# Attention product of a linear-attention layer in two column groups of 64

**Trace summary.** The page is one execution under the profiler, slowest core; times in us unless marked ns, Lnnn a source line. Parts: engine busy times, 40 slices in busy tenths (PEclk is TensorE's granted clock), DMA queues, the critical chain, the costliest instruction groups (busy, mean ns, idle before and its releaser), DMA issues.

```text
span 808.6 us, 13671 instructions
## 1 busy us (share of the span) xinstructions
PE 783.3 (97%) x4761; PEld 406.6 (50%) x4761; DVE 715.2 (88%) x1392; ACT 493.6 (61%) x1168; POOL 399.4 (49%) x401
## 2 busy tenths in 40 slices
PE   6999898999999999999999999999999999999986
PEld 5445444454545545454555545455554545555452
DVE  5798999989898898989989898998889899898995
ACT  4478575675847566584746659474766847472651
POOL 1273955454535446453545546344554544354642
PEclk9999999999999999999999999999999999999999
DMA  8846857767668776756768676775868576483635
GB/s 316 287 83 127 183 100 183 139 143 167 121 163 158 169 150 146 163 115 177 147 167 156 159 142 131 168 146 161 152 170 142 138 160 135 118 157 92 123 61 157
DMA packets 292558, 122.72 MB, mean 152 GB/s; under 512 B 267820, under 2 KB 268536, under 8 KB 292488
## 3 DMA queue, kind: packets, MB, share of 16 engines
q1 hardware_dynamic: 292352, 121.74, 67.2%
q10 hardware_dynamic: 136, 0.10, 0.1%
HBM read 38.90 MB, written 16.84 MB: 69 GB/s over the span
## 4 chain that ended last, share of the span: by engine, by line
PE 82%; DVE 11%; ACT 3%; issue 2%; DMA 1%; POOL 1%; POOLq 0%; DVEq 0%; ACTq 0%; SPq 0%
PE bank L1213 78%; ACT q L602 1%; PE bank L1290 1%; DVE yhat L920 1%; DVE v_lo L905 1%; DVE y_stats L980 1%; DVE yhat L975 1%; PE bank L1245 1%; DMA hT<-xh_split 1%; DVE x_stats L722 1%; DVE yhat L913 1%; DVE kT L887 1%; PE bank L1238 0%; PE bank L1301 0%; DVE v L900 0%
## 5 line engine op out<-in xcount | busy, mean ns | idle before, releaser
L1213 PE MATMUL bank<-wo_hi,hT 128*128 128x512 f16 x512 | 156.3, 380 | 3.7 <-DMA hT<-xh_split 2.8
L1213 PE MATMUL bank<-wv_hi,xT 128*128 128x512 f16 x512 | 155.9, 381 | 3.4 <-DVE yhat L975 3.4
L1213 PE MATMUL bank<-wq_hi,xT 128*128 128x512 f16 x512 | 155.2, 379 | 0.6 <-DVE v L900 0.5
L582 ACT ACTIVATE kT<-kT,k_bias 128x512 f32<-128x512 f32 x64 | 45.6, 713 | 167.7 <-DVE k_bias L896 167.7
L415 POOL TENSOR_TENSOR kq_split<-kT,kq_split 128x512 f16<-128x512 f32 x64 | 81.1, 1275 | 131.7 <-ACT kq_split L589 131.5
L1213 PE MATMUL bank<-xT,wk_hi 128*128 128x512 f16 x480 | 143.3, 380 | 0.0
L602 ACT ACTIVATE q<-q,q_bias 128x64 f32<-128x64 f32 x512 | 128.7, 333 | 23.8 <-DVE q_bias L935 23.4
L419 POOL TENSOR_TENSOR kq_split<-q,kq_split 128x512 f16<-128x512 f32 x64 | 74.2, 1159 | 113.0 <-ACT kq_split L606 113.0
L411 POOL TENSOR_TENSOR xh_split<-h,xh_split 128x512 f16<-128x512 f32 x63 | 78.9, 1262 | 58.6 <-ACT xh_split L577 58.6
L1213 PE MATMUL bank<-wv_lo,xT 128*128 128x512 f16 x256 | 97.5, 381 | 0.0
L1213 PE MATMUL bank<-wo_lo,hT 128*128 128x512 f16 x256 | 97.3, 380 | 0.0
(11 more groups left out here) (180 smaller groups left out, 1501.6 us busy)
## 6 DMA issues: line engine op xcount, KB each, us to landing
xin<-in_x SPq DMA_DIRECT2D x15, 1024.0 KB, 5.4
out<-xin SPq DMA_DIRECT2D x15, 1024.0 KB, 5.0
mod_all<-mod_rows_scratch SPq DMA_DIRECT2D x16, 512.0 KB, 4.1
mask_raw<-in_mask_BxSx_fk SPq DMA_DIRECT2D x16, 256.0 KB, 5.6
xin<-in_L_cond_W_emb SPq DMA_DIRECT2D x2, 1024.0 KB, 14.4
xin<-in_x SPq DMA_DIRECT2D x4, 256.0 KB, 3.9
h<-in_L_cond_Wk SPq DMA_DIRECT2D x4, 256.0 KB, 5.8
q<-in_L_cond_Wv SPq DMA_DIRECT2D x1, 1024.0 KB, 8.2
```

What stands on the lines that cost most here:

```text
L582: nc.scalar.activation(kT[:, f, :], kT[:, f, :], ACT.Exp, bias=k_bias[:, f:f + 1], accum_out=k_sum[:, f:f + 1]).then_inc(kexp_ready, 1)
L1213: last = nc.tensor.matmul(dst, left, right, start=(n == 0), stop=(n == len(pairs) - 1))
```

**Starting point.**

| what | value |
|---|---|
| time, median of 3 runs | 808.98 us (808.13 to 809.22) |
| time of the profiled execution | 810.41 us |
| span of its profile | 808.6 us |
| TensorE matmul busy | 783.3 us (97%), 4761 instructions |
| VectorE busy | 715.2 us (88%) |
| ScalarE busy | 493.6 us (61%) |
| GpSimd busy | 399.4 us (49%) |
| chain of waits that ended last | PE 82%, DVE 11%, ACT 3%, issue 2% |
| mean granted TensorE clock | 0.994 of full |

**Computes.**

```python
q = softmax(q.reshape(b, t, h, dh), axis=-1)
k = softmax(k.reshape(b, t, h, dh), axis=1)
v = ((xn @ Wv + bv) * src_mask).reshape(b, t, h, dh)
att = einsum('bnhd,bnhl->bhdl', k, v)          # 64 x 64 for each head
y = einsum('bnhd,bhdl->bnhl', q, att).reshape(b, t, d)
hh = _ln(y, ln2_w, ln2_b) * (1.0 + scale) + shift
out = x + silu(hh) @ W_out + b_out
```

**Modification.** The attention product of one block of features becomes, for each head, matmuls with 64 columns of k as weights, at column position 0 or 64 of the array. v's high and low part lie side by side, so one matmul streams 64 columns of each; each of k's two parts is multiplied with both, so the product of the two low parts is now part of the sum. VectorE adds the two halves in a reduction and then scales them.

```diff
-        v_hi, v_lo = sb("v_hi", [P, NT, D], F16), sb("v_lo", [P, NT, D], F16)
-        att = sb("att", [P, NF, DH])
+        v_split = sb("v_split", [P, NT, 2, D], F16)
+        att_sum, att = sb("att_sum", [P, NF, DH]), sb("att", [P, NF, DH])
...
             def attention_out(i):
                 dve.wait_ge(kinv_ready, i + 1)
                 dve.wait_ge(att_done, i + 1)
-                pairs = ATT_BANK[:].rearrange("p (f c) -> p f c", f=NF)
-                for e in range(2):
-                    lanes = slice(e * DH, (e + 1) * DH)
-                    nc.vector.tensor_tensor(att[lanes, :, :], pairs[lanes, :, lanes],
-                                            k_inv[lanes, :].unsqueeze(2).to_broadcast([DH, NF, DH]), ALU.mult).then_inc(att_ready, 1)
+                nc.vector.tensor_reduce(att_sum[:], ATT_BANK[:].rearrange("p (f a c) -> p f c a", f=NF, a=2), AX.X,
+                                        ALU.add).then_inc(attsum_ready, 1)
+                dve.wait_ge(attsum_ready, i + 1)
+                nc.vector.tensor_tensor(att[:], att_sum[:], k_inv[:].unsqueeze(2).to_broadcast([P, NF, DH]), ALU.mult).then_inc(att_ready, 1)
...
                 for f in range(NF):
-                    cols = slice(f * P, (f + 1) * P)
-                    last = product(ATT_BANK[:, cols], split_pairs(
-                        NT, lambda b: k[:, f, HI, b, :], lambda b: k[:, f, LO, b, :],
-                        lambda b: v_hi[:, b, cols], lambda b: v_lo[:, b, cols]))
+                    for b in range(NT):
+                        for part in (HI, LO):
+                            for e in range(2):
+                                head, lanes = f * P + e * DH, slice(e * DH, (e + 1) * DH)
+                                last = nc.tensor.matmul(
+                                    ATT_BANK[lanes, f * P:(f + 1) * P].rearrange("p (a c) -> p a c", a=2), k[:, f, part, b, lanes],
+                                    v_split[:, b, :, head:head + DH], start=(b == 0 and part == HI),
+                                    stop=(b == NT - 1 and part == LO), tile_position=(0, e * DH))
                 last.then_inc(att_done, 1)
...
             def out_product(j, t, banks):
                 if j == 0 and t == 0:
                     pe.wait_ge(wolo_ready, NF)
                 if t == 3 and j + 1 < B:
-                    pe.wait_ge(att_ready, 2 * (j + 2))
+                    pe.wait_ge(attsum_ready, j + 2)
```

More of the change, by code:

```diff
@@ L197, in attention_kernel @@
             sem(n) for n in ("v_ready", "vlo_ready", "xlo_ready", "x0lo_ready", "xplo_ready"))
-        att_ready, attlo_ready = sem("att_ready"), sem("attlo_ready")
+        attsum_ready, att_ready, attlo_ready = sem("attsum_ready"), sem("att_ready"), sem("attlo_ready")
         y_ready, ystat_ready, ymv_ready = (sem(n) for n in ("y_ready", "ystat_ready", "ymv_ready"))
@@ L592, in v_high @@
                 act.wait_ge(v_ready, NT * i + t + 1)
-                nc.scalar.activation(v_hi[:, t, :], v[:, t, :], ACT.Copy,
+                nc.scalar.activation(v_split[:, t, HI, :], v[:, t, :], ACT.Copy,
                                      scale=mask_col[:, NT * i + t:NT * i + t + 1]).then_inc(vhi_ready, 1)
@@ L612, in att_high @@
             def att_high(i):
-                act.wait_ge(att_ready, 2 * i + 2)
+                act.wait_ge(att_ready, i + 1)
                 for e in range(2):
@@ L904, in v_low @@
                 dve.wait_ge(vhi_ready, NT * i + t + 1)
-                nc.vector.scalar_tensor_tensor(out=v_lo[:, t, :], in0=v[:, t, :], scalar=mask_col[:, NT * i + t:NT * i + t + 1],
-                                               in1=v_hi[:, t, :], op0=ALU.mult, op1=ALU.subtract).then_inc(vlo_ready, 1)
+                nc.vector.scalar_tensor_tensor(out=v_split[:, t, LO, :], in0=v[:, t, :], scalar=mask_col[:, NT * i + t:NT * i + t + 1],
+                                               in1=v_split[:, t, HI, :], op0=ALU.mult, op1=ALU.subtract).then_inc(vlo_ready, 1)
             def centred(j, t):
@@ L1316, in k_products @@
                         else:
-                            pe.wait_ge(att_ready, 2)
+                            pe.wait_ge(attsum_ready, 1)
                     if i >= 2:
```

**After the run.** Faster: a run takes 0.87% less time than it did.

The changed kernel takes 801.85 us (801.26 to 802.76, 4 runs), the kernel before on the same chip 809.1 us (808.13 to 809.24). The ratio is 0.9913, with a 95% interval of 0.9897 to 0.9929: 7.2 us less. The forecast was 803.7 us, between 797 and 817 us.

A forecast was written before the change was run, and what follows sets the result against it. The prediction took TensorE to bound the kernel, busy for 97% of the span. From 808.98 us it took 5.6 us saved on TensorE and added 0.3 us for VectorE: 803.7 us, between 797 and 817 us.

The forecast's parts named there:

- this mechanism: Attention product on TensorE: two column groups run side by side, so a batch needs 32 times 56 ns, 0.9 us less.
- Its way to the slower side: Attention product: loads and issue hold 64 matmuls at 56 ns, 3.56 us a batch, about 827 us; slower had chance 0.32.
- 64 ns for a pair: Attention product: allowance in case 64-wide loads are not hidden; 2.05 us a batch, a gain of 0.6 us.
- 0.25 us a batch: TensorE around the attention product: cost of changing from full array to column groups and back, 0.25 us.
- 0.35 us saved in a batch: Attention product: gain of 0.6 us less 0.25 us for changing mode leaves 0.35 us.
- multiplied by 16: All 16 batches: TensorE's cost is paid once for each, so 0.35 us times 16 gives 5.6 us.
- VectorE's extra work: After the attention product: two 421 ns multiplies become a reduction near 686 ns and one multiply, 0.3 us more a batch.
- its cost into the last batch: Last batch: TensorE waits for VectorE's result, so 0.3 us lies on the path; free while TensorE has queued work.

**Why the time fell by 7 us, and which terms of the forecast were off.**

The main cause: two column groups of TensorE's array stream at the same time. The changed kernel starts two 64-wide matmuls 3 to 4 ns apart and the next two 56 ns after the first two, where the full-width ones started singly every 56 ns. The 64 starts of one attention product, in 32 pairs, so lie within 1.76 us, where the 48 starts before took 2.62 us. With the very same instructions, but all of one head ahead of all of the other, the starts fell back to 56 ns apart, and the kernel took 821.9 us instead of 802.1 us, slower than before the change (809.7 us beside it). In these traces half the width alone makes nothing faster; only the neighbour in the other group does. The forecast had this mechanism right. Its way to the slower side was that loads and issue hold each of 64 matmuls at 56 ns, for about 827 us. The 56 ns for each came once the order was taken away, but not by loads or issue: where the matmuls of one group streamed 64 columns, that group's starts came as close as 29 ns with as many loads. A lone group needs 56 ns for 128 columns, as the full array does.

The Trainium skill, "TensorE: Matmul & The Clock Gate", section "Part 3: Packing small matmuls — row/col tiling", gives about 4 ns for each further tile on top of the length of one matmul. The 3 to 4 ns between the two starts of a pair agree.

What lay between the mechanism and the time:

- The forecast took 64 ns for a pair, as an allowance for loads and issue. Measured were 56 ns, just the distance between two full-width matmuls of 128 columns. Issue and loads did not show: when half of the pairs streamed 64 columns instead of 128, the steps behind those pairs fell to 29 ns with the number of matmuls and loads unchanged.
- For going from the full array to groups and back the forecast took 0.25 us a batch; 0.2 us is what was measured: from the start of the last q matmul to the start of the first output matmul behind the attention product it takes 2.22 us, of which 0.22 us are an ordinary step and 1.79 us the 32 pairs. The Trainium skill, "TensorEngine Tiling (Array Packing)", section "Key Properties", says that a change of tiling mode drains the engine. The traces show a delay that fits this, 0.31 us ahead of the first grouped matmul instead of 0.22 us, but not the drain itself: the record of the full-width matmul ahead lasts 0.38 us, so that the grouped one starts before it ends.
- Together the forecast had 0.35 us saved in a batch; measured were 0.67 us (from one attention product to the next, in the middle of the kernel, 46.13 us instead of 46.80 us). This term was mis-sized, at about half, mostly by the 64 ns for a pair.
- The forecast then multiplied by 16, as if TensorE set the pace in every batch. This step failed. Only the 11 periods from the fifth to the sixteenth attention product pay in full, 7.3 us. Up to the fifth product 0.9 us arrive of the 2.7 us that four products save, and from the last product on nothing is gained and 0.7 us is lost. That makes 7.6 us, and 7.2 us in the medians, not 16 times 0.67 or 10.7 us. Too small a term times too large a count gave 5.6 us, and the two errors partly cancelled: that the forecast of 803.7 us lay within 2 us of the measured 801.9 us is in part luck.
- VectorE's extra work, the sum of the two halves, was sized right: a reduction of 691 ns and a multiply of 424 ns instead of two multiplies of 421 ns, 0.27 us a batch. It was placed wrong. The forecast put its cost into the last batch, where the stretch from the attention product to the first y matmul went from 6.20 to only 6.26 us. It is in the first four batches that VectorE's work shows; the forecast had it cost nothing there. Without the reduction (only the half from v's high part used) they took 184.5 us instead of 186.1 us. With the old work on VectorE and TensorE's product shortened as much by leaving out a quarter of it (36 full-width matmuls) they took 184.5 us too, so 2.5 us of the 2.7 us arrived. These runs show that VectorE's added work takes 1.6 us there; they don't show through which single wait. The granted clock is no rival: a second profile of the changed kernel had one stretch at 1.2 GHz in these batches, as the two runs of 184.5 us had, where the first had two, and it took 186.1 us again. The wait of TensorE for VectorE's first reading of a product y (`yhat`), 3.4 us before, was 4.5 us after the change and 3.6 us without the reduction.
- At the end TensorE is idle for 4.3 us instead of 3.4 us before the last y product (the product of q with the attention result), as it now finishes its own part sooner while the rest takes as long. The granted clock behind that wait is lower: this is how the windows of 4.4 us from the first y matmul on read, first before the change, then after it (the column before the last two is the clock, 1.00 being 2.4 GHz and 0.50 being 1.2 GHz):

```profile
778.60:783.00 4.40, 4.38 (x40) 3.55 (x41) 3.71 (x8) 0.00 (x0) 1.48 (x2) 0.61 0.40 75
```

```profile
769.40:773.80 4.40, 4.36 (x38) 4.09 (x39) 3.08 (x7) 0.14 (x1) 1.16 (x1) 0.50 0.36 70
```

Before the change the clock fell only once those first matmuls had started, after the change it was low from the first one on. The first 12 of them lie on the chain of waits. Its pieces there, before and after:

```profile
778.62 0.86 PE bank L1213 x12
```

```profile
769.44 1.47 PE bank L1214 x12
```

That is 0.6 us, as much as the stretch up to the end has grown. The other kernels side with this. With all of one head ahead of all of the other, TensorE was idle for 2.7 us there, the clock behind it was at 2.4 GHz, and the stretch from the first y matmul to the end took 30.0 us, as in the kernel before. In the other five traces, the one with full-width matmuls among them, TensorE was idle for 3.8 to 4.6 us, those first matmuls started 107 ns apart as after the change, and the stretch took 30.6 us. No run changed the idle time alone, so the step from it to the lower clock is read from eight traces and not tested by itself.

**What to carry to other kernels.**

Column groups pay in full only for matmuls issued alternately to the groups: in runs of 8 one attention product gained 0.25 us instead of 0.68 us, in runs of 32 it lost 0.9 us. Look at the distance between starts, not at the length of one matmul, and let the group be the innermost loop. What one group streams sets the pace of a pair, so compare streamed columns times pairs with the old sum, and add some 0.2 us for each visit. Then multiply a saving on the busiest engine only by the stages in which it never waits. At the end of this kernel the saving became a longer wait, and in the first batches work added to the second busiest engine took most of it back, although the same work was free in between.

**What the runs showed of the hardware.**

- A matmul of the other group seems to start ahead of earlier ones of the busy group. With heads in two runs of 32, the thirtieth start lies 6 ns behind the twenty-ninth, while three of the first head were still to start. That it was the other head's is inferred from the gap, as no two starts of a lone group lay closer than 55 ns.
- The loads of 64-wide weights have records of 110 ns, longer than the 98 ns of the full-width ones, and yet are hidden: the pairs come at 56 ns, and at 29 ns where a stream of 64 columns went before.
- The second start in a group after the change from the full array comes 80 ns behind the first, not 56 ns, in each order of the heads that was run.
